# One decoder layer on eight cores: key weights split by quarters, context parts loaded ahead of the last deviations, expert biases by one-hot columns

## The chip, the cores and the metric

The program runs on all 8 cores of one Trainium2 chip, two dies of four cores. Each core computes 2 of the 16 sequences and no core waits for another, but all of them load the same weights and their own context at the same time. The metric is the device time in microseconds of the slowest core. In the profile PE is TensorE's matmul (PEld its weight load), DVE VectorE, ACT ScalarE, POOL GpSimd and SP SyncE; every DMA of this kernel is issued by SP, in one order.

## What is computed

A decoder layer: self-attention with rotary positions and a signed softmax over 56 tokens, a gated cross layer over the tokens and a context of 1500 rows, and a mixture of 16 experts of which 4 are weighed in per token.

```python
x = x + attn(layernorm(x))                      # 16 heads of 128
ln_out = _ln(layernorm(x), ln_w, ln_b)          # cross layer: fp8-rounded q, k, v, qx
core = _gqa(q, k, v)
kx, vx = jnp.split(einsum('bsi,oi->bso', cond, w_kv_x), 2, axis=-1)   # cond: 1500 rows
kx = _ln(kx.reshape(b, sc, g, d), kxln_w, kxln_b)
xout = _gqa(qx, kx, vx)
x = x + catq(core, xout) @ wproj * scale
h = jnp.einsum('mh,eoh->emo', t, w1) + b1[:, None, :]                 # 16 experts
act = a * sigmoid(1.702 * a) * (b + 1.0)
y = jnp.einsum('emi,edi->emd', act, w2) + b2[:, None, :]
x = x + einsum('me,emd->md', G, y)
```

## The kernel before

All 112 token rows of a core (2 sequences of 56) lie on the partitions. Four phases run one after the other, each with a function that returns one instruction list per engine: attention, cross, context, experts. Inside the first three, an engine's list comes from a table of steps with times (`A_...`, `X_...`, `C_...`), sorted by `in_order`; the DMAs have tables of their own (`attention_loads`, `cross_loads`, `context_loads`), so a step's place in the table is its place in that engine's queue. Every engine runs its own list strictly in order and waits on semaphores.

**Splitting into hi and lo.** Products that need more accuracy are made of three matmuls: ACT copies the operand to a rounded type (hi), POOL or DVE subtracts to get lo, and TensorE adds hi*hi, hi*lo and lo*hi.

**Keys of the context.** `KeyUnits` computes the inverse deviation of every context key: 48 units (`k_project`, six matmuls of 512 columns each, line 218) run through attention and cross between the other work. Their weights `wk_raw` come in two halves (4 key heads each), one DMA per half. DVE takes each half's mean off (`key_centre`, lines 545 to 547), ACT makes `wk_hi` (`key_hi`, line 455), DVE makes `wk_lo` (`key_lo`, line 551). Each of these operations covers both 128-row parts of the contraction (KC = 2), so 1024 elements per partition. A unit waits for the whole half and for the context part's lo (`cT_lo_done`) ahead of its first matmul. ACT squares a unit, DVE sums it (line 205), and POOL takes the power. The result goes to memory (`store_rows`, line 238) and comes back spread over 128 partitions (`load_deviations`, line 250, 750 KB per chunk of queries).

**Context phase.** 14 chunks of 128 query rows: scores (line 1385), deviation and maximum on DVE (line 1324), exponential and scaling on ACT (lines 1226, 1233), transposes (line 1393), hi and lo of the weights (lines 1239, 1339), then `mix` (line 1407) against the context itself, whose parts of 375 KB are loaded to `stageC` (line 1182), split by ACT (line 1272) and by POOL (line 1298). `stageC` lies over the buffers `sq` of the key units. At the end come the projection (line 1433) and the residual.

**Expert phase.** Layer norm (DVE, with the power on POOL, line 1582), two transposes of x (line 1645), `x_hi` and `xT` on ACT (lines 1553, 1555), then for every expert a hidden layer (six matmuls of 512 columns, line 1656, plus one for the bias, line 1660), activation, transposes and the output layer (line 1673). The biases `b_raw` are 16 rows of 512, loaded twice (rows 0 and 64; the second copy is for their lo part) into a buffer that POOL zeroes first. The bias matmul's stationary operand is `sel[:, e, :]`, 128 x 112, made by ACT (line 1548) from `sel_rows` (POOL, line 1580). The attention phase adds its biases in the same way (line 625).

In `scalar` of the expert phase the order is: `sel`, the rounded biases `b_r` (line 1550), `x_hi`, `xT`, then the weights of experts 2 and 3 (line 127). In `sync` the biases come after four weight DMAs, behind a wait for POOL's zeroing.

## Time and profile before

| | us |
|---|---|
| three runs | 429.26, 428.83, 416.33 (median 428.83) |
| the profiled execution | 414.97 |
| its longest span (core 1) | 413.2 |
| its shortest span (core 7) | 404.1 |
| TensorE busy on core 1 | 367.8 (89%) |
| chain that ended last: PE, DMA, DVE, ACT, POOL | 59%, 11%, 10%, 8%, 5% |

The profiled execution lasts 414.97 us where its slowest core's span is 413.2, so 1.8 us lie outside of the span. Rows with a duration give the start in us from the span's start, the duration, the engine, the line of the kernel, the operation with its tiles (output `<-` inputs), the shapes, and in brackets how long the engine was idle before it and what released it. A line can be a helper's (line 127 is the hi part and line 134 the lo part of any expert's first weights). A row of a window has the stretch and its length, then the busy time of PE, PEld, DVE, ACT and POOL with the number of instructions, the granted TensorE clock as a share of full speed, the share of time in which the DMA engines were busy, and GB/s.

### The profile page before, as it was taken

How to read it: one execution, taken by the hardware profiler on the slowest of the kernel's cores; microseconds unless marked ns; L12 is line 12 of the kernel's file. 1: busy time of each engine (PE TensorE's matmuls, PEld its weight loads, DVE VectorE, ACT ScalarE, POOL GpSimd, SP SyncE). 2: the span in 40 equal slices, each digit the busy share in tenths (PEclk: the TensorE clock that was granted, in tenths of full speed). 3: DMA queues.
4: the chain of work that ended last, by engine and by line, in shares of the span. 5: the costliest groups of instructions: out<-in, count | busy, mean ns of one | idle time of the engine just before them, and what ended most of it. 6: DMA issues, size and time to landing. Idle time of an engine off the chain costs nothing.

```text
span 413.2 us, 5748 instructions; the slowest of 8 cores (404.1 to 413.2 us)
## 1 busy us (share of the span) xinstructions
PE 367.8 (89%) x1943; PEld 293.7 (71%) x1943; DVE 240.4 (58%) x556; ACT 228.5 (55%) x452; POOL 147.2 (36%) x130
## 2 busy tenths in 40 slices
PE   3599999997999999878698999999999997188997
PEld 1257676875756666666577999997999897166775
DVE  2846757552674767842464366346336575469995
ACT  2434764731858765550876567456655755275652
POOL 1343648465446636700302012001310154355640
PEclk9799999998999999899899999999999999779999
DMA  6936243611652320005599423233650039999200
GB/s 139 346 90 209 46 186 95 234 51 26 144 161 104 103 102 0 2 1 130 124 192 229 142 76 112 76 75 76 190 187 1 29 102 301 300 333 348 75 2 11
DMA packets 21132, 53.20 MB, mean 129 GB/s; under 512 B 2816, under 2 KB 7888, under 8 KB 20976
## 3 DMA queue, kind: packets, MB, share of 16 engines
q1 hardware_dynamic: 21104, 52.84, 43.5%
q8 instruction: 16, 0.26, 0.3%
q14 instruction: 12, 0.10, 0.1%
HBM read 52.62 MB, written 0.21 MB: 128 GB/s over the span
## 4 chain that ended last, share of the span: by engine, by line
PE 59%; DMA 11%; DVE 10%; ACT 8%; POOL 5%; issue 4%; SPq 2%; DVEq 0%; ACTq 0%; POOLq 0%
PE banks L218 12%; PE banks L1407 10%; PE banks L1385 10%; DMA sq<-ctx_dram 6%; PE banks L1656 5%; PE banks L1393 3%; PE banks L955 3%; PE banks L621 3%; PE banks L1673 3%; POOL krs L197 2%; DMA stageT<-ctxT_dram 2%; DMA sq<-w_dram 2%; DMA d_b_raw<-b_dram 2%; PE banks L987 1%; ACT c_P L1226 1%
## 5 line engine op out<-in xcount | busy, mean ns | idle before, releaser
L1339 DVE TENSOR_TENSOR PT_lo<-banks,PT_hi 125x512 fp32r<-125x512 f32 x42 | 27.8, 684 | 37.1 <-ACT PT_hi L1239 37.0
L1239 ACT ACTIVATE PT_hi<-banks 125x512 fp32r<-125x512 f32 x42 | 24.1, 595 | 41.0 <-PE banks L1393 41.0
L1298 POOL TENSOR_TENSOR c_c_lo<-sq,c_c_hi 125x768 fp32r<-125x768 f32 x8 | 14.7, 1842 | 87.0 <-ACT c_c_hi L1272 87.0
L1407 PE MATMUL banks<-PT_hi,c_c_hi 125*128 125x256 f32 (+1 forms) x144 | 44.3, 307 | 0.2 <-issue 0.2
L205 DVE TENSOR_REDUCE kss<-sq 125x4 f32<-125x512 f32 x48 | 32.5, 681 | 18.7 <-ACT sq L179 18.5
L1407 PE MATMUL banks<-PT_lo,c_c_hi 125*128 125x256 f32 (+1 forms) x144 | 43.3, 300 | 0.0
L1407 PE MATMUL banks<-PT_hi,c_c_lo 125*128 125x256 f32 (+1 forms) x144 | 43.3, 300 | 0.0
L179 ACT ACTIVATE sq<-banks 125x512 f32<-125x512 f32 x48 | 28.7, 598 | 22.1 <-PE banks L218 22.1
L197 POOL TENSOR_TENSOR krs<-kss,mhalf 125x16 f32<-125x16 f32 x12 | 35.5, 2962 | 1.0
L1385 PE MATMUL banks<-cT_hi,q_hi 128*128 128x500 f32 x84 | 34.5, 411 | 0.6 <-ACT rows L233 0.6
L1393 PE MATMUL banks<-ident,c_P 128*125 128x128 f32 x168 | 25.4, 286 | 9.1 <-ACT c_P L1233 8.5
L1385 PE MATMUL banks<-cT_hi,q_lo 128*128 128x500 f32 x84 | 33.0, 393 | 0.0
L1385 PE MATMUL banks<-cT_lo,q_hi 128*128 128x500 f32 x84 | 32.9, 392 | 0.0
L1393 PEld LDWEIGHTS banks<-ident,c_P 128*125 128x125 f32 x168 | 22.8, 194 | 12.7 <-ACT c_P L1233 11.3
L1233 ACT ACTIVATE c_P<-c_P,c_rsum 128x500 f32<-128x500 f32 x42 | 28.4, 705 | 3.2 <-DVE c_rsum L1334 3.2
L1324 DVE CUSTOM_DVE_ANT_0 c_P<-banks,inv_dev 128x1500 f32<-128x1500 f32 x12 | 20.6, 1720 | 13.6 <-PE banks L1385 13.6
L1407 PEld LDWEIGHTS banks<-PT_hi,c_c_hi 125*128 125x128 f32 x144 | 27.2, 189 | 0.7 <-issue 0.4
L1407 PEld LDWEIGHTS banks<-PT_lo,c_c_hi 125*128 125x128 f32 x144 | 27.3, 190 | 0.5
L1407 PEld LDWEIGHTS banks<-PT_hi,c_c_lo 125*128 125x128 f32 x144 | 27.3, 189 | 0.0
L621 PE MATMUL banks<-w,a_xT 128*112 128x512 f32 x48 | 25.9, 667 | 1.0 <-DMA w<-w_dram 1.0
L218 PE MATMUL banks<-wk_hi,PT_hi 128*125 128x512 f32 x48 | 22.6, 471 | 2.0 <-POOL PT_lo L186 2.0
L218 PE MATMUL banks<-wk_hi,cT_hi 128*125 128x512 f32 x48 | 20.4, 424 | 4.4 <-DVE wk_lo L551 4.4
(297 smaller groups left out, 922.2 us busy)
## 6 DMA issues: line engine op xcount, KB each, us to landing
w<-w_dram SPq DMA_DIRECT2D x24, 512.0 KB, 6.4
d_w_raw<-w_dram SPq DMA_DIRECT2D x8, 512.0 KB, 9.1
d_w<-w_dram SPq DMA_DIRECT2D x16, 256.0 KB, 9.7
stageT<-ctxT_dram SPq DMA_DIRECT2D x15, 250.0 KB, 7.8
sq<-ctx_dram SPq DMA_DIRECT2D x8, 375.0 KB
stageT<-proj_w_dram SPq DMA_DIRECT2D x9, 256.0 KB, 5.1
spare<-attn_wo_dram SPq DMA_DIRECT2D x4, 512.0 KB, 6.6
sq<-w_dram SPq DMA_DIRECT2D x4, 512.0 KB, 10.5
```

The source lines that it names most:

```text
L179: act.activation(k.sq[u % 4], k.p_keys[u % 2][0:TT_C], ACT.Square, scale=float(D) ** -0.5).then_inc(k.k_squared, 1)
L197: pool.tensor_tensor(out, sums, half, ALU.pow).then_inc(k.k_powed, 1)
L205: dve.tensor_reduce(out, k.sq[u % 4], AX_X, ALU.add).then_inc(k.k_summed, 1)
L218: ins = pe.matmul(k.p_keys[u % 2][0:TT_C].rearrange("p g e -> p (g e)"), x[:, kc, t0:t0 + TT_C], w[:, kc, half * CH:(half + 1) * CH], star ...
L621: pe.matmul(k.pj[n % 2], xT[:, kc, :], k.w[n % NW][:, kc, :], start=kc == 0, stop=False)
L1233: act.mul(at, at, rsum[:, i % 4:i % 4 + 1]).then_inc(scaled, 1)
L1239: act.activation(k.PT_hi[0:TT_C, SLOT_OF[i], 4 * r:4 * r + 4, :], turned_at(i, r), ACT.Copy).then_inc(PT_hi_done, 1)
L1339: dve.tensor_tensor(k.PT_lo[0:TT_C, at[0], at[1], :], turned_at(i, r), k.PT_hi[0:TT_C, at[0], at[1], :].bitcast(F32), ALU.subtract).then_i ...
L1385: ins = pe.matmul(scores(i)[:, t, :], x[:, kc, b, m * QR:(m + 1) * QR], c[:, kc, :], start=n == 0, stop=n == len(terms) - 1)
L1393: ins = pe.transpose(turned_at(i, r)[:, a, :], P[i % 2][:, j * TT_C:(j + 1) * TT_C], k.ident[:])
L1407: ins = pe.matmul(mixed_at(n, kc), c[:, j, kc * 128:(kc + 1) * 128], p[0:TT_C, slots(n), j, :], start=j == 0 and t == 0, stop=j == NT_C - ...
L1656: pe.matmul(ph[e % NPH][:], x[:, kc, :], w[e % R1][:, kc, :], start=n == 0, stop=False)
```

## The change

Three edits and new tables.

1. **Quarters.** `key_centre`, `key_hi` and `key_lo` now work on a quarter (one half of the columns, one of the two contraction parts, 512 elements per partition). The first unit of each half waits matmul by matmul for the quarter and the context part that it reads.
2. **Context parts.** The first two `stageC` loads move from the context phase into `sync` of the cross phase, ahead of the last `store_rows`, behind a wait for the last sum of the key units.
3. **Biases.** `sel` and `sel_rows` are gone. `hot` (48 x 16, made once on POOL at the start) serves both phases; a bias matmul's stationary operand is one column of it, repeated 112 times. `LO_ROW` is 32, the buffers have 48 rows. In the expert phase `b_raw` is loaded three times (rows 0, 16, 32) ahead of the weights of experts 2 and 3, without a zeroing; `b_r` and its lo part come ahead of `x_hi` on ACT and ahead of the layer norm's power on POOL, ACT converts expert 2's weights ahead of `x_hi`, and the bias matmul is the first of an expert instead of the last; those of experts 0 to 3 stand ahead of the first hidden layer.
4. **Tables.** Nearly all numbers of the step tables are new.

```diff
 def project(self, pe, u):
-        pe.wait_ge(k.cT_lo_done, n + 1)
-        if u < UNITS_N:
-            pe.wait_ge(k.wk_lo_done, half + 1)
+        first_of_half = u < UNITS_N and tile == 0
+        if not first_of_half:
+            pe.wait_ge(k.cT_lo_done, n + 1)
...
         for i, (x, w, kc) in enumerate(terms):
+            if first_of_half:
+                pe.wait_ge(k.wk_lo_done if w is k.wk_lo else k.wk_hi_done, KC * half + kc + 1)
+                pe.wait_ge(k.cT_lo_done if x is lo else k.cT_hi_done, n + 1)
...
-A_CONTEXT = {"key_centre": (-5.7, -0.43), "key_hi": (-0.86, 1.43), "key_lo": (-1.71, 2.86)}
+A_CONTEXT = {"key_centre": (-5.8, -5.78, -0.45, 1.2), "key_hi": (-1.67, -0.15, 1.05, 1.47), "key_lo": (-1.81, -1.66, 2.8, 2.86)}
...
                 if step == "store":
+                    if n == B - 1:
+                        sp.wait_ge(k.k_summed, NU)
+                        for p in range(2):
+                            sp.dma_start(k.stageC[p], k.d_ctx[0, :, PC * p:PC * (p + 1), :]).then_inc(k.c_loaded[p], 16)
                     keys.store_rows(sp, n)
...
 def expert_phase, sync
             sp.wait_ge(k.mixed, MIX_STEPS * len(GROUPS))
+            for row in (0, E, LO_ROW):
+                sp.dma_start(b_raw[row:row + E, :], k.d_b1).then_inc(b_loaded, 16)
             load_w1(sp, k, EARLY)
...
-                    sp.wait_ge(b_zeroed, 2)
-                    for row in (0, LO_ROW):
-                        sp.dma_start(b_raw[row:row + E, :], k.d_b1).then_inc(b_loaded, 16)
                     sp.wait_ge(k.projected_out, 1)
 scalar
-            act.wait_ge(sel_done, 2)
-            act.activation(sel[:], sel_rows[:].unsqueeze(2).to_broadcast([128, E, T2]), ACT.Copy).then_inc(sel_ready, 1)
-            act.wait_ge(b_loaded, 64)
+            act.wait_ge(b_loaded, 32 + 48)
             act.activation(b_r[:], b_raw[:], ACT.Copy).then_inc(b_copied, 1)
+            upper(EARLY)
             act.wait_ge(x_turned, 3)
 gpsimd
-            pool.wait_ge(k.out_done, len(GROUPS))
-            pool.memset(b_raw[:], 0.0).then_inc(b_zeroed, 1)
-            pool.wait_ge(k.projected_out, 1)
-            pool.tensor_tensor(sel_rows[:], k.ident[:, 0:E], k.ident[:, LO_ROW:LO_ROW + E], ALU.add).then_inc(sel_done, 1)
+            pool.wait_ge(b_copied, 1)
+            pool.wait_ge(k.w1_lo_done[0], EARLY)
+            pool.tensor_tensor(b_r[LO_ROW:], b_raw[LO_ROW:], b_r[LO_ROW:].bitcast(F32), ALU.subtract).then_inc(b_ready, 1)
+            pool.wait_ge(b_ready, 2)
             pool.wait_ge(k.ln_var, 3)
             pool.tensor_tensor(rstd[:], ve[:], k.mhalf[0:T2, 0:2], ALU.pow).then_inc(k.ln_rstd, 1)
 tensor
+            def hidden_bias(e):
+                pe.matmul(ph[e % NPH][:], k.hot[:, e:e + 1].to_broadcast([HOT, T2]), b_r[:], start=True, stop=False)
```

How the queues stand now, at the three places that matter. First DVE at the start of the attention phase (`spare_52` holds the raw key weights, `a_w_mean` their means, `tok` the rotated tokens). Before, and then after the change:

```order
L545 TENSOR_REDUCE a_w_mean<-spare_52 128x8
L546 TENSOR_SCALAR a_w_mean<-a_w_mean 128x8
L547 TENSOR_TENSOR spare_52<-spare_52,a_w_mean 128x2x512
L551 TENSOR_TENSOR wk_lo<-spare_52,wk_hi 128x2x512
L545 TENSOR_REDUCE a_w_mean<-spare_52 128x8
L546 TENSOR_SCALAR a_w_mean<-a_w_mean 128x8
L547 TENSOR_TENSOR spare_52<-spare_52,a_w_mean 128x2x512
L567 TENSOR_TENSOR tok<-spare_51,tables 112x512
```

```order
L550 TENSOR_TENSOR spare_52<-spare_52,a_w_mean 128x512
L548 TENSOR_REDUCE a_w_mean<-spare_52 128x4
L549 TENSOR_SCALAR a_w_mean<-a_w_mean 128x4
L550 TENSOR_TENSOR spare_52<-spare_52,a_w_mean 128x512
L554 TENSOR_TENSOR wk_lo<-spare_52,wk_hi 128x512 x2
L548 TENSOR_REDUCE a_w_mean<-spare_52 128x4
L549 TENSOR_SCALAR a_w_mean<-a_w_mean 128x4
L550 TENSOR_TENSOR spare_52<-spare_52,a_w_mean 128x512
L570 TENSOR_TENSOR tok<-spare_51,tables 112x512
```

Both quarters of the first half are centred, then their two lo parts follow; only one quarter of the second half now stands ahead of the first `tok`.

Second, SP where the cross phase hands over to the context phase (`sq` is the buffer of the context parts, `inv_dev` of the deviations, `stageT` and `c_stage` of the transposed context of the second sequence). Before, and then after:

```order
L238 DMA deviation_rows<-rows 96x125
L250 DMA inv_dev_49<-deviation_rows 80x1500
L250 DMA inv_dev_49<-deviation_rows 48x1500
L1182 DMA sq<-ctx_dram 125x768 x3
L250 DMA inv_dev_50<-deviation_rows 64x1500 x2
L1185 DMA stageT<-ctxT_dram 128x2x250 x3
L250 DMA inv_dev_49<-deviation_rows 48x1500
L250 DMA inv_dev_49<-deviation_rows 80x1500
L1185 DMA c_stage<-ctxT_dram 128x2x250
L1182 DMA sq<-ctx_dram 125x768
```

```order
L788 DMA sq<-ctx_dram 125x768 x2
L241 DMA deviation_rows<-rows 96x125
L253 DMA inv_dev_49<-deviation_rows 80x1500
L253 DMA inv_dev_49<-deviation_rows 48x1500
L1192 DMA stageT<-ctxT_dram 128x2x250
L1189 DMA sq<-ctx_dram 125x768
L253 DMA inv_dev_50<-deviation_rows 64x1500 x2
L1192 DMA stageT<-ctxT_dram 128x2x250
L253 DMA inv_dev_49<-deviation_rows 48x1500
L253 DMA inv_dev_49<-deviation_rows 80x1500
L1192 DMA stageT<-ctxT_dram 128x2x250
L1189 DMA sq<-ctx_dram 125x768
```

Two context parts went ahead of the row store; the third stands one DMA further back, and the loads of the transposed context are spread.

Third, POOL at the start of the expert phase (`d_b_r` the rounded biases, `d_rstd` the layer norm's power, the others lo parts of expert weights). Before, and then after:

```order
L134 TENSOR_TENSOR q_lo<-sq,q_hi 128x512 x2
L1577 MEMSET d_b_raw 128x512
L1580 TENSOR_TENSOR d_sel_rows<-ident 128x16
L1582 TENSOR_TENSOR d_rstd<-d_ve,mhalf 112x2
L1586 TENSOR_TENSOR d_b_r<-d_b_raw,d_b_r 64x512
```

```order
L134 TENSOR_TENSOR q_lo<-sq,q_hi 128x512 x2
L1581 TENSOR_TENSOR d_b_r<-d_b_raw,d_b_r 16x512
L1584 TENSOR_TENSOR d_rstd<-d_ve,mhalf 112x2
L134 TENSOR_TENSOR q_lo<-w_raw_late_5_53,q_hi 128x512
L134 TENSOR_TENSOR PT_lo<-w_raw_late_5_54,PT_hi 128x512
```

The zeroing and `sel_rows` are gone and the biases' lo part stands ahead of the power.

## Rows read from the trace of the kernel before

**Rows 1.** Cores: span from first to last instruction, mean granted TensorE clock.
```profile
core 1: 413.2 us, clock 0.967
core 2: 411.7 us, clock 0.963
```

**Rows 2.** Core 1, two stretches of the context phase, busy us per engine.
```profile
186.00:227.00 41.00, 33.58 (x178) 28.28 (x179) 18.10 (x35) 23.26 (x36) 7.03 (x4) 0.96 0.77 168
227.00:323.00 96.00, 95.08 (x592) 88.39 (x592) 46.11 (x95) 55.02 (x91) 11.21 (x8) 1.00 0.35 101
```

**Rows 3.** Core 1, timeline of the start: key weights and first unit.
```profile
12.51 0.62 ACT L172 ACTIVATE cT_hi<-stageT 128x500 fp32r<-128x500 f32 x1 [6.06 <-DMA stageT<-ctxT_dram]
13.04 1.06 ACT L455 ACTIVATE wk_hi<-spare 128x1024 fp32r<-128x1024 f32 x1
...
14.12 1.32 DVE L551 TENSOR_TENSOR wk_lo<-spare,wk_hi 128x1024 fp32r<-128x1024 f32 x1 [1.12 <-ACT wk_hi L455]
...
15.59 0.76 PE L218 MATMUL banks<-wk_hi,cT_hi 128*125 128x512 f32 x1 [4.40 <-DVE wk_lo L551]
```

**Rows 4.** Core 1, a window of the first unit (columns as rows 2).
```profile
16.00:18.00 2.00, 2.00 (x6) 1.50 (x6) 1.93 (x4) 0.62 (x1) 0.74 (x2) 0.50 1.00 379
```

**Rows 5.** First unit and cross phase's first matmul: core 5, core 7; core 1.
```profile
14.33 0.76 PE L218 MATMUL banks<-wk_hi,cT_hi 128*125 128x512 f32 x1 [3.79 <-DVE wk_lo L551]
113.86 0.59 PE L955 MATMUL banks<-w,b_xq 128*112 128x512 f32 x1
...
12.74 0.76 PE L218 MATMUL banks<-wk_hi,cT_hi 128*125 128x512 f32 x1 [2.96 <-DVE wk_lo L551]
111.64 0.59 PE L955 MATMUL banks<-w,b_xq 128*112 128x512 f32 x1
...
115.86 0.59 PE L955 MATMUL banks<-w,b_xq 128*112 128x512 f32 x1
```

**Rows 6.** Core 1, timeline around the start of the context phase.
```profile
171.79 0.68 DVE L205 TENSOR_REDUCE kss<-sq 125x4 f32<-125x512 f32 x1
...
187.15 11.84 SPq L1182 DMA_DIRECT2D sq<-ctx_dram  x3
...
192.53 0.21 DVE L1330 TENSOR_SCALAR c_ebias<-qb,c_mx 128x1 f32<-128x1 f32 x1
...
195.90 0.84 ACT L1272 ACTIVATE c_c_hi<-sq 125x768 fp32r<-125x768 f32 x1 [10.10 <-DMA sq<-ctx_dram]
...
199.26 2.07 PE L1393 MATMUL banks<-ident,c_P 128*125 128x128 f32 x8 [4.82 <-ACT c_P L1233]
...
224.55 0.84 ACT L1272 ACTIVATE c_c_hi<-sq 125x768 fp32r<-125x768 f32 x1 [2.47 <-DMA sq<-ctx_dram]
```

**Rows 7.** Core 1, the last part of that stage (columns as rows 2).
```profile
210.00:227.00 17.00, 14.88 (x94) 12.94 (x94) 8.23 (x16) 12.03 (x19) 3.37 (x2) 1.00 0.98 215
```

**Rows 8.** Core 1, start of the expert phase, by engine POOL, DVE, ACT, PE.
```profile
350.77 2.97 POOL L134 TENSOR_TENSOR q_lo<-sq,q_hi 128x512 fp32r<-128x512 f32 x2 [2.03 <-ACT q_hi L127]
...
354.33 0.72 POOL L1582 TENSOR_TENSOR d_rstd<-d_ve,mhalf 112x2 f32<-112x2 f32 x1
...
356.48 0.43 DVE L1595 TENSOR_TENSOR x<-x,d_xh 112x256 f32<-112x256 f32 x1
356.94 1.29 DVE L134 TENSOR_TENSOR q_lo<-sq,q_hi 128x512 fp32r<-128x512 f32 x2
...
361.54 0.63 ACT L1550 ACTIVATE d_b_r<-d_b_raw 128x512 fp32r<-128x512 f32 x1 [5.43 <-DMA d_b_raw<-b_dram]
...
362.71 1.19 PE L1656 MATMUL banks<-q_hi,d_x_hi 128*112 128x512 f32 x2 [6.27 <-ACT d_x_hi L1553]
```

**Rows 9.** The same place: core 2's first hidden layer, then core 7's POOL and DVE.
```profile
360.88 0.77 PE L1656 MATMUL banks<-q_hi,d_x_hi 128*112 128x512 f32 x1 [4.19 <-ACT d_x_hi L1553]
...
350.85 1.26 POOL L1586 TENSOR_TENSOR d_b_r<-d_b_raw,d_b_r 64x512 fp32r<-64x512 f32 x1 [1.36 <-ACT d_b_r L1550]
350.92 1.48 DVE L1595 TENSOR_TENSOR x<-x,d_xh 112x256 f32<-112x256 f32 x1
```

156 lines of the change are left out of this document (76 added, 80 removed).

## Prediction

> **What bounds the kernel now.** I read the list of cores first: the time is core 1's span of 413.2 us [rows 1], and the profiled execution lasts 414.97 us, so 1.77 us lie around the span. Then the windows by stage. Between 227 and 323 us TensorE is busy for 95.08 of 96 us [rows 2]; there only less matmul work would help, and the change removes none. So what can be won stands where TensorE waits, and I looked for the largest waits of TensorE on core 1 and asked of each what ended last.
>
> There are three. At the start the first key unit waits 4.40 us for the lo part of the key weights [rows 3], and TensorE then runs at a clock of 0.50, the 1.2 GHz level [rows 4]. In the first 41 us of the context phase TensorE is busy for 33.58 us, so 7.4 us are idle [rows 2]; the largest piece is the 4.82 us ahead of the first transposes. ACT was ready to exponentiate when DVE had the bias, at 192.74 (192.53 + 0.21), but its queue stood at the hi part of the first context part, which had waited 10.10 us for its DMA [rows 6]. At the start of the expert phase the first hidden layer waits 6.27 us, because ACT's queue stood 5.43 us at the biases, whose DMA was still under way, and `x_hi` is behind them [rows 8]. All three edits aim at these waits, so I price them one by one.
>
> **Start, by quarters.** Nothing is removed: the same elements are centred, rounded and subtracted, in pieces of half the size. The first context part is rounded at 12.51 and the hi part of the weights begins at 13.04, 1.06 us for a half [rows 3], so a quarter is about 0.53 us and the first matmul may go at 13.6 instead of 15.59. DVE's lo part costs 1.32 us for a half, so about 0.66 a quarter: 14.3 and 14.9. The last matmul of the unit then goes shortly after 14.9 and the unit is complete at about 15.6. Before, six matmuls filled a window of 2.00 us at the low clock [rows 4], so the unit that began at 15.59 was complete a little after 18. That is 2.5 us. Does an early start last? The other cores say so: core 5 had its first unit at 14.33 and reached the cross phase at 113.86, core 1 at 15.59 and 115.86 [rows 3, 5], so 1.3 us became 2.0; core 7, at 12.74, reached it at 111.64, 4.2 us ahead of core 1. I take 2.5; the bounds are 0 (another wait takes it) and 4.2. The added instructions (two more reductions, means, subtractions, hi and lo parts) lie on DVE and ACT while these wait for the first loads. The weights of the second chunk now stand ahead of the second half's key weights in SP's queue, and the rotation of the first tokens stands behind one quarter of that half on DVE: what is late next is that quarter.
>
> **Context parts.** The last sum of the key units ends at 172.5 (171.79 + 0.68); behind it the two loads go out some 14 us earlier than at 187.15 [rows 6]. The wait that it adds to SP delays only the row store, which needs TensorE's and ACT's later work anyway. ACT can then round the first part while the first scores run, and exponentiate at 192.74 instead of 196.74 (195.90 + 0.84): 4.0 us, and TensorE's wait of 4.82 shrinks to about 0.8. Next, SP stood 11.84 us in three issues, as the third waits for the first part's lo [rows 6]; now this part is done before, and the DMAs behind it, which filled 0.98 of the time from 210 to 227 [rows 7], start up to 10 us earlier. ACT's later wait of 2.47 us for the fourth part at 224.55 [rows 6] goes with it; I count 1.0 for it, as TensorE has other work in a part of that time. Together 5.0. The bounds are 2.0 (the transfers still set the end of this stage) and 7.4 (all of its idle time).
>
> **Biases.** With the biases loaded ahead of the weights of experts 2 and 3, ACT is free when the transposes are there. What ends last then is DVE's lo part of expert 0: DVE began it at 356.94, 1.29 for two, so it was there at 357.6, against the hidden layer's 362.71 [rows 8]. The new order costs something here. POOL finishes the lo parts of experts 0 and 1 at 353.74 (350.77 + 2.97) and then makes the biases' lo part, 1.26 us by core 7's row, before the power, so this starts at 355.0 instead of 354.33 [rows 8, 9]: 0.7 us on the path of the layer norm. And POOL's lo part of expert 2 may now run beside DVE's short operations behind the power. On core 7 such an operation took 1.48 us beside POOL, on core 1 the same one 0.43 alone [rows 8, 9], so 1.05 for one block. I take half a block, 0.5: the hidden layer starts at 357.6 + 0.7 + 0.5 = 358.8, 3.9 us earlier. But core 2 is only 1.5 us behind core 1 in its span [rows 1], and its first hidden layer stood at 360.88 [rows 9]; it gains 1.8 less and becomes the slowest, at 411.7 - 2.1 = 409.6 where core 1 would be at 409.3. So this edit is worth 3.6 us of the longest span at most; I take 3.0 and the bounds 1.0 and 4.4.
>
> The four bias matmuls that go ahead of the first hidden layer lie in TensorE's wait; behind it the chain through gates and activation on DVE has to be waited for all the same, so I count nothing. The other twelve cost what they cost before, as they move the same 512 columns. Dropping `sel` and the zeroing takes work from ACT and POOL in their idle time: nothing. The other table numbers swap neighbours in the queues; I count them at nothing, with 1.5 us either way in the range.
>
> **Sum.** 2.5 + 5.0 + 3.0 = 10.5 us, and 414.97 - 10.5 = 404.5 us. This is against the profiled execution; the median of the runs shown, 428.83 us, lies 3.3% above it, their fastest, 416.33, only 0.3%.
>
> **A rule of the skill on the shared port.** The sentences above price POOL beside DVE by one row, 1.48 against 0.43. The Trainium skill (SBUF: State Buffer, "SBUF: two separate sides") says that DVE and GpSimd share a port pair that one instruction holds to its end while the other blocks fully. The row on core 7 agrees: 1.48 us beside an operation of 1.26. By this rule the loss is whole blocks, not half of one, and the place is the layer norm's chain; that is the second rival.
>
> **Rivals.**
> The middle stays bound by transfers: the DMA share was 0.98 in the last 17 us [rows 7] and only 0.75 MB of the stage is moved out. Against it speaks that SP stood still for 11.84 us before. Then the middle gives 2.0: 2.5 + 2.0 + 3.0 = 7.5, 407.5 us. Chance 0.20.
> POOL blocks the layer norm: two whole blocks of 1.05 instead of half a block, 1.6 us more on every core, so 404.5 + 1.6 = 406.1 us. For it: expert 2's hi part is now made before `x_hi`, so POOL can start right behind the power. Chance 0.10.
> The change doesn't do what it says: the early start is taken back by the reordered attention queues, and the biases' DMA still lands late behind expert 0's and 1's weights. Then 412 to 415 us. Chance 0.08.
> Slower: the low clock lasts. The first unit now comes with gaps between its matmuls, and TensorE may stay at 1.2 GHz where it rose to full speed soon after 20 us before. Work at half the clock costs half of the time spent there. To eat 10.5 us and make the kernel slower, the low level would have to last 21 us longer, to beyond 40 us. Against it: TensorE waits less than before, and core 1 fell to 0.50 [rows 4] after its wait of 4.40 us [rows 3]. The Trainium skill (TensorE: Matmul & The Clock Gate, "Part 1: The HAM clock gate") calls the low level the default that sustained activity releases, which fits the order of things in those two rows. Time then 415 to 418 us, chance 0.04.
>
> **How the numbers follow.** The forecast has the rest, 0.58. The range reaches down to all upper bounds together (4.2 + 7.4 + 4.4 = 16.0, 399 us) and up over the case without a gain (415) to the slower one, 418 us; that leaves out less than 2 in 10. A measurement of this kernel tells about 2% from no change; 2% below 414.97 is 406.7 us. Most of the forecast (0.48 of 0.58), most of the port's case (0.06), and a third of the case with bound transfers (0.07) lie below it: faster 0.61. Slower by 2% is over 423 us, a clock that stays low even longer: 0.03. Within 2%: 0.36.
>
> **What would show it.** In the changed kernel's profile: the first key unit before 14 us on core 1 and complete by 16, with no window at 0.50 behind it; the cross phase's first matmul near 113.4; ACT's first hi part of the context before 190 with no DMA wait, TensorE's wait ahead of the first transposes under 1.5 us, and no wait of ACT at the fourth part; the biases' hi part before the transposes of x, and about 3.0 us between these transposes and the first hidden layer on every core. I would be wrong if SP's new wait for the key units held back the row store, if a core's first hidden layer waited for something that none of these steps names, or if the idle time came back as waits for DVE or POOL in the attention phase.

## The result and the profile after

| | before | after |
|---|---|---|
| median of 20 runs | 427.04 | 411.90 |
| ratio of undisturbed runs | | 0.9957, 95% interval 0.9938 to 0.9976 |
| the profiled execution | 414.97 | 413.41 |
| its longest span | 413.2 (core 1) | 411.6 (core 3) |

The medians mislead, because more of the runs of the kernel before were slowed by a lower clock on a die; the ratio leaves those out. The change makes the kernel 0.43% faster, 1.8 us of 415, where I forecast 10.5.

The list of cores of the changed kernel, against [rows 1]:

```profile
core 1: 406.5 us, clock 0.979
core 3: 411.6 us, clock 0.979
core 7: 406.8 us, clock 0.979
```

Core 1 is 6.7 us shorter, core 7 2.7 us longer. To see where each microsecond went I took six marks from the timelines of all eight cores: the first matmul of the first key unit, the first of the cross phase, the first context score, the last mix, the last projection, and the first hidden layer. The table gives the time between marks, as a mean over the eight cores (each core's own difference, summed and divided by eight); the last column is the slowest core of each kernel.

| stretch (us, mean of 8 cores) | before | after | after minus before | slowest core: 1 before, 3 after |
|---|---|---|---|---|
| start to first key unit | 14.9 | 12.7 | -2.2 | 15.6, 13.2 |
| to the first cross matmul | 99.7 | 101.5 | +1.9 | 100.3, 102.4 |
| cross phase | 69.3 | 68.6 | -0.8 | 70.2, 68.6 |
| context, first score to last mix | 155.8 | 151.7 | -4.0 | 156.9, 152.5 |
| to the last projection | 10.7 | 11.0 | +0.3 | 9.3, 11.9 |
| to the first hidden layer | 7.7 | 7.2 | -0.5 | 10.5, 7.0 |
| first hidden layer to the end | 50.8 | 55.5 | +4.7 | 50.5, 56.0 |

All three waits that I aimed at have shrunk. The start, against [rows 3], on core 1, rows of TensorE in the timeline:

```profile
11.20 0.49 PE L221 MATMUL banks<-wk_hi,cT_hi 128*125 128x512 f32 x1 [1.01 <-ACT wk_hi L458]
12.61 0.62 PE L221 MATMUL banks<-wk_lo,cT_hi 128*125 128x512 f32 x1 [0.91 <-DVE wk_lo L554]
...
14.35 0.63 PE L221 MATMUL banks<-wk_hi,cT_lo 128*125 128x512 f32 x1
```

The context's start on core 3, against [rows 6]: ACT's hi part of the first part has no DMA wait, and the first transposes wait 0.94 us instead of 4.82 (core 1) or 4.01 (core 3 of the kernel before):

```profile
183.78 0.83 ACT L1279 ACTIVATE c_c_hi<-sq 125x768 fp32r<-125x768 f32 x1
184.13 0.46 PE L1392 MATMUL banks<-cT_hi,q_hi 128*128 128x500 f32 x1 [0.56 <-ACT rows L236]
...
195.05 1.20 PE L1400 MATMUL banks<-ident,c_P 128*125 128x128 f32 x7 [0.94 <-ACT c_P L1240]
```

The experts' start on core 3, against [rows 8]: the biases' hi part stands at 345.60 without a wait, and from the transposes to the hidden layer it is 2.5 us on every core:

```profile
345.60 0.61 ACT L1552 ACTIVATE d_b_r<-d_b_raw 48x512 fp32r<-48x512 f32 x1
...
351.55 1.26 POOL L134 TENSOR_TENSOR q_lo<-w_raw_late,q_hi 128x512 fp32r<-128x512 f32 x1
351.70 1.26 DVE L276 TENSOR_SCALAR d_xn<-x,d_rstd,d_shift 112x256 f32<-112x256 f32 x1
353.07 0.64 PE L1643 MATMUL banks<-ident,d_xn 112*128 112x112 f32 x2 [4.09 <-DVEq L298]
353.64 2.05 PE L1647 MATMUL banks<-d_b_r,hot 48*112 48x512 f32 x4
355.61 1.20 PE L1659 MATMUL banks<-q_hi,d_x_hi 128*112 128x512 f32 x2
```

But the expert phase behind it takes 56.0 us instead of 50.5, and the attention phase 1.9 us more. TensorE's steady rhythm in the experts shows it. First its matmuls, then its weight loads, changed kernel, core 3:

```profile
373.97 0.48 PE L1647 MATMUL banks<-d_b_r,hot 48*112 48x512 f32 x1
374.38 0.71 PE L1659 MATMUL banks<-PT_hi,d_x_hi 128*112 128x512 f32 x2
374.93 0.63 PE L1659 MATMUL banks<-PT_lo,d_x_hi 128*112 128x512 f32 x2
...
376.05 1.03 PE L1673 MATMUL banks<-d_w,d_aT 128*112 128x256 f32 x4
377.01 0.48 PE L1647 MATMUL banks<-d_b_r,hot 48*112 48x512 f32 x1
```

```profile
373.96 0.17 PEld L1647 LDWEIGHTS banks<-d_b_r,hot 48*112 48x112 f32 x1 [0.34 <-issue]
374.37 0.27 PEld L1659 LDWEIGHTS banks<-PT_hi,d_x_hi 128*112 128x112 f32 x2 [0.24 <-issue]
...
377.00 0.17 PEld L1647 LDWEIGHTS banks<-d_b_r,hot 48*112 48x112 f32 x1 [0.34 <-issue]
```

From one bias matmul to the next it is 377.01 - 373.97 = 3.04 us. The kernel before, in rows not shown so far, has its output layers 383.63 - 380.95 = 2.68 us apart:

```profile
380.95 1.03 PE L1673 MATMUL banks<-d_w,d_aT 128*112 128x256 f32 x4
...
383.21 0.39 PE L1660 MATMUL banks<-d_b_r,d_sel 128*112 128x512 f32 x1
...
383.63 0.59 PE L1673 MATMUL banks<-d_w,d_aT 128*112 128x256 f32 x2
```

Two gaps per expert stand out: the load of the bias's own weights starts 0.34 us after the load ahead of it has ended, and the next one again 0.24 us late. In the kernel before neither load has such a gap. From 2.68 to 3.04 us it is 0.36 us per expert, and for the twelve experts behind the first four 12 x 0.36 = 4.3 us.

### The profile page after: what moved, and what is told of

Its sections match the earlier page's. It is cut to its first block, busy times and chain, and to the rows that moved or that the text cites. A ratio compares the mean times of both kernels' runs of the same rounds, so it can differ in the third digit from the quotient of the medians.

```text
span 411.6 us, 5763 instructions; the slowest of 8 cores (406.5 to 411.6 us)
## 1 busy us (share of the span) xinstructions
PE 376.6 (91%) x1943; PEld 291.5 (71%) x1943; DVE 248.3 (60%) x564; ACT 227.0 (55%) x452; POOL 142.1 (35%) x128
## 4 chain that ended last, share of the span: by engine, by line
PE 68%; DVE 15%; ACT 5%; POOL 5%; issue 4%; DMA 2%; SPq 0%; DVEq 0%; POOLq 0%; ACTq 0%
PE banks L1414 15%; PE banks L1392 11%; PE banks L221 10%; PE banks L1659 6%; PE banks L1400 4%; PE banks L624 4%; PE banks L962 3%; PE banks L1673 3%; POOL krs L197 2%; DMA spare<-ctx_wk_dram 2%; PE banks L1647 2%; ACT c_P L1233 2%; DVE c_P L1331 1%; DVE kss L205 1%; PE banks L1425 1%
## 5 line engine op out<-in xcount | busy, mean ns | idle before, releaser
L1305 POOL TENSOR_TENSOR c_c_lo<-sq,c_c_hi 125x768 fp32r<-125x768 f32 x8 | 14.9, 1868 | 78.4 <-ACT c_c_hi L1279 78.4
L1233 ACT ACTIVATE c_P<-c_P,c_ebias 128x1500 f32<-128x1500 f32 x14 | 21.7, 1550 | 13.7 <-DVE c_ebias L1337 13.7
L1400 PE MATMUL banks<-ident,c_P 128*125 128x128 f32 x168 | 24.2, 278 | 4.7 <-ACT c_P L1240 3.4
L624 PE MATMUL banks<-w,a_xT 128*112 128x512 f32 x48 | 24.8, 641 | 0.4 <-ACT a_xT L455 0.4
```

Of the source, the lines that this page charges most:

```text
L624: pe.matmul(k.pj[n % 2], xT[:, kc, :], k.w[n % NW][:, kc, :], start=kc == 0, stop=False)
L1233: act.activation(P[i % 2][:], P[i % 2][:], ACT.Exp, scale=SCALE, bias=ebias[:, i % 2:i % 2 + 1], accum_out=esum[:, i % 4:i % 4 + 1]).then_ ...
L1400: ins = pe.transpose(turned_at(i, r)[:, a, :], P[i % 2][:, j * TT_C:(j + 1) * TT_C], k.ident[:])
```

## The experiments

In the four runs of the first group only the expert phase's bias matmul and what feeds it differ from the changed kernel: e2_rows128 and e3_sel128 load the biases eight times instead of three, e1_contig48 and e3_sel128 add one ACT operation that makes the contiguous operand `sel`. All ratios, with their 95% intervals, are to the kernel before on the same chip, which takes about 415 us there, so 0.01 is 4.15 us. "Period" is the time from one expert's bias matmul to the next one's.

### Rows, repeated column, or place?

**e1_contig48**: 48 rows, contiguous operand.

```diff
+            act.activation(sel[:], k.hot[:].bitcast(F32).unsqueeze(2).to_broadcast([HOT, E, T2]), ACT.Copy).then_inc(sel_ready, 1)
-                pe.matmul(ph[e % NPH][:], k.hot[:, e:e + 1].to_broadcast([HOT, T2]), b_r[:], start=True, stop=False)
+                pe.matmul(ph[e % NPH][:], sel[:, e, :], b_r[:], start=True, stop=False)
```

> The changed kernel with the expert phase's stationary operand of the bias matmul made contiguous again (48 rows x 16 x 112, one ACT operation of about 2 us behind the biases' hi part), still 48 rows. Theory R (rows): the changed kernel's expert period is 3.05 us against 2.73 before because a matmul of 48 rows beside matmuls of 128 rows cannot have its weights loaded under the matmul ahead of it, nor the next one's under it; then nothing changes here, the period stays 3.05 and a step from the bias matmul to the next stays about 0.41 us, time 411 to 413 us. Theory B (broadcast): the repeated reading of one column makes the weight load slow or bare; then the step falls to 0.23 us, the period to 2.73, and the time to about 408 us (12 x 0.32 = 3.8 us less). Theory V (other engines bound the longer period): nothing changes in either.

Measured 0.9938 (0.9898 to 0.9979), 412.23 us. The period stays at 3.05 us (bias matmuls at 381.95 and 385.00 on core 4). The repeated column is not the cause.

**e2_rows128**: 128 rows, repeated column.

```diff
-            for row in (0, E, LO_ROW):
+            for row in range(0, 128, E):
-                pe.matmul(ph[e % NPH][:], k.hot[:, e:e + 1].to_broadcast([HOT, T2]), b_r[:], start=True, stop=False)
+                pe.matmul(ph[e % NPH][:], k.hot[:, e:e + 1].to_broadcast([128, T2]), b_r[:], start=True, stop=False)
```

> The changed kernel with the one-hot column and the biases widened to 128 rows in the expert phase (the rows from 48 on are zero in the column; the biases are loaded 8 times instead of 3), the column still read as a repeated one. Theory R (rows): the weight loads are hidden again, the step from the bias matmul to the next is 0.23 us instead of 0.41, the period 2.73 instead of 3.05, the time about 408 us (12 x 0.32 = 3.8 us less than the changed kernel). Theory B (broadcast): all stays at 0.41, 3.05 and 411 to 413 us. Theory V (other engines bound the period): the step falls to 0.23 but the period stays at 3.05, TensorE waits in its place, and the time stays.

Measured 0.9802 (0.9735 to 0.9869), 406.4 us. TensorE's matmuls and loads on core 1:

```profile
381.08 0.58 PE L1647 MATMUL banks<-d_b_r,hot 128*112 128x512 f32 x1
381.50 0.62 PE L1659 MATMUL banks<-q_hi,d_x_hi 128*112 128x512 f32 x2
381.97 0.63 PE L1659 MATMUL banks<-q_lo,d_x_hi 128*112 128x512 f32 x2
...
383.09 1.03 PE L1673 MATMUL banks<-d_w,d_aT 128*112 128x256 f32 x4
383.77 0.58 PE L1647 MATMUL banks<-d_b_r,hot 128*112 128x512 f32 x1
```

```profile
381.06 0.18 PEld L1647 LDWEIGHTS banks<-d_b_r,hot 128*112 128x112 f32 x1
381.27 0.41 PEld L1659 LDWEIGHTS banks<-q_hi,d_x_hi 128*112 128x112 f32 x2
...
383.74 0.18 PEld L1647 LDWEIGHTS banks<-d_b_r,hot 128*112 128x112 f32 x1
```

The period is 2.69 us and no load is late. The step from the bias matmul to the next that I named as a sign stays 0.42, though, and isn't 0.23: this is the first matmul behind the output layer. What went are 0.28 us ahead of it (0.96 from the output layer to the bias matmul, now 0.68) and 0.08 behind it (0.55 for the next two matmuls, now 0.47). Theory R holds by its period and its time; that sign was badly chosen.

**e3_sel128**: 128 rows and a contiguous operand.

```diff
+        sel = sb("sel", [128, E, T2], F32R)
-                pe.matmul(ph[e % NPH][:], k.hot[:, e:e + 1].to_broadcast([HOT, T2]), b_r[:], start=True, stop=False)
+                pe.matmul(ph[e % NPH][:], sel[:, e, :], b_r[:], start=True, stop=False)
```

> As the run with 128 rows, and the stationary operand contiguous too (128 x 16 x 112), so the expert phase's bias matmul is that of the kernel before, with the early loads and the early place of the changed one. Theories R and B both expect a period of 2.73 us and about 408 us here; only theory V (VectorE, ScalarE or the order with the bias matmul first bounds the period) expects 3.05 us and 411 to 413 us.

Measured 0.9801 (0.9763 to 0.9839), the same as with the repeated column: bias matmuls at 380.14, 382.82 and 385.51 on core 5. No other engine bounds the period.

**e4_last**: 48 rows, but last of its expert from expert 4 on.

```diff
-                if e >= NPH:
-                    hidden_bias(e)
+                if e >= NPH:
+                    ins = hidden_bias(e, True)
```

> The changed kernel with the bias matmul of experts 4 to 15 last of its expert, as before, still 48 rows and a repeated column. If the place of the matmul matters (it is now the first of a group and stands behind the output layer, whose operands are f32), the period falls from 3.05 toward 2.73 us and the time to about 408 us. Theory R (rows) expects no gain: the two bare weight loads only move, period 3.05, 411 to 413 us; in this place the load behind the bias matmul is that of the transposes (0.18 us instead of 0.17).

Measured 0.9930 (0.9906 to 0.9954), period 3.01 us (380.88 and 383.89 on core 1). The place is worth 0.03 us per expert.

### The attention phase, and which row counts

**e5_rows_both**: e2_rows128, and 112 rows in the attention phase's twelve bias matmuls; the rows from 48 on are zero.

```diff
-                    pe.matmul(k.pj[n % 2], k.hot[:, n:n + 1].to_broadcast([HOT, T2]), b_r, start=False, stop=True).then_inc(k.projected, 1)
+                    pe.matmul(k.pj[n % 2], k.hot[0:T2, n:n + 1].to_broadcast([T2, T2]), b_r, start=False, stop=True).then_inc(k.projected, 1)
```

> The changed kernel with 128 rows in the expert phase's bias matmul (as the second run) and 112 rows in the attention phase's twelve (the one-hot column's and the biases' rows from 48 on are zero), columns still repeated. Theory R (a matmul of 48 rows leaves its own and the next weight load bare): from the first key unit to the first cross matmul the changed kernel takes 101.5 us on the mean of the cores, the kernel before 99.7; this run takes 99.5 to 99.9, and the time falls by 1.5 to 2.5 us below that of the second run (407.5): 405 to 406. Rival O (the new order of the attention queues took back the gain of the start): it stays at 101.5 us and at 407 to 407.6 us.

Measured 0.9742 (0.9701 to 0.9783), 403.41 us, with e9_bias_ahead (0.9743) the lowest ratio here, and faster than both kernels of the case. The stretch from the first key unit to the cross phase is 98.3 us on the mean, and the first cross matmul comes at 111.2 instead of 114.2: the twelve matmuls of 48 rows cost 3.1 us there, 0.26 each. The traces show the same price at each of them: from the matmul ahead of a bias matmul to the one behind it (start to start, the middle value over all cores from 30 us on) it is 0.93 us in the changed kernel and 0.67 here. Its expert phase takes 49.8 us.

**e10_rows64_80**: the same kernel, 64 rows in the experts, 80 in attention.

```diff
-k.hot[0:T2, n:n + 1].to_broadcast([T2, T2]), b_r,
+k.hot[0:80, n:n + 1].to_broadcast([80, T2]), b_r[0:80],
-k.hot[:, e:e + 1].to_broadcast([128, T2]), b_r[:]
+k.hot[0:64, e:e + 1].to_broadcast([64, T2]), b_r[0:64]
```

> The same kernel with 64 rows in the expert phase's bias matmul and 80 rows in the attention phase's (rows cut from the same zero-padded operands, so the result is the same). It asks which row counts leave the weight loads bare. If 64 rows behave as 48 do, the expert period is 3.05 us again (against 2.69) and the expert phase 4 to 6 us longer; if only fewer rows than 64 are dear, it stays at 2.69. If 80 rows behave as 112, the stretch from the first key unit to the first cross matmul stays at 98.3 us; if they behave as 48, it is 101.5 us.

Measured 0.9856 (0.9796 to 0.9916). In the experts 64 rows behave like 48: the period is 3.05 us. In attention 80 rows behave like 112: the stretch is 98.5 us, and from the matmul ahead of a bias matmul to the one behind it is 0.67 us. Each of the two counts was tried in one phase only. The groups of the bias's weight loads on core 3, by line and shape (busy time and mean ns, then the idle time ahead of them and what ended it); the changed kernel, this one, and e5_rows_both:

```profile
L1647 PEld LDWEIGHTS banks<-d_b_r,hot 48*112 48x112 f32 x16 | 3.1, 203 | 4.7 <-issue 4.5
```

```profile
L1647 PEld LDWEIGHTS banks<-d_b_r,hot 64*112 64x112 f32 x16 | 3.1, 199 | 4.7 <-issue 4.5
```

```profile
L1647 PEld LDWEIGHTS banks<-d_b_r,hot 128*112 128x112 f32 x16 | 3.2, 209 | 1.1 <-issue 0.4
```

The load itself takes the same 0.2 us in all three; its lateness is what differs, 4.7 against 1.1 us over 16.

**e14_rows48**: the kernel before, with only the rows of its bias matmuls cut.

```diff
-LO_ROW = 64
+LO_ROW, HOT = 32, 48
-                    pe.matmul(k.pj[n % 2], sel[:, n, :], b_r, start=False, stop=True).then_inc(k.projected, 1)
+                    pe.matmul(k.pj[n % 2], sel[0:HOT, n, :], b_r[0:HOT], start=False, stop=True).then_inc(k.projected, 1)
-                pe.matmul(ph[e % NPH][:], sel[:, e, :], b_r[:], start=False, stop=True).then_inc(hidden, 1)
+                pe.matmul(ph[e % NPH][:], sel[0:HOT, e, :], b_r[0:HOT], start=False, stop=True).then_inc(hidden, 1)
```

> The kernel before with only the rows of its bias matmuls cut from 112 and 128 to 48 in both phases (the biases' lo copy moved from row 64 to row 32; same instructions, same order, same contiguous operand). If the rows are the whole cause, this kernel is slower than before by what widening them gave back: 2.5 us in the attention phase (first unit to first cross matmul 102 us instead of 99.7) and 4 to 6 us in the expert phase (a period of 3.05 instead of 2.73 us, and a second stretch at the low clock): 421 to 423 us where before is 415, ratio 1.015 to 1.02. If it comes out within 2 us of before, the cost needs another part of the change as well.

Measured 1.0189 (1.0125 to 1.0254), 422.93 us: 7.8 us more for reading fewer rows, with the same instructions in the same order (the lo copy of the biases moves from row 64 to row 32). The first cross matmul comes 2.7 us later, and the expert phase takes 55.2 us on the mean instead of 50.8. The second fall of the clock that I expected there came on none of its eight cores. The same group of its core 3 and of the kernel before:

```profile
L1660 PEld LDWEIGHTS banks<-d_b_r,d_sel 48*112 48x112 f32 x16 | 2.9, 180 | 6.6 <-issue 6.6
```

```profile
L1660 PEld LDWEIGHTS banks<-d_b_r,d_sel 128*112 128x112 f32 x16 | 2.9, 183 | 1.0
```

### The parts alone, on the kernel before

**e6_quarters**: the quarters' code and their row of the table (`A_CONTEXT`).

> The kernel before with the quarters of the key weights alone (its centring, hi and lo parts in the changed kernel's places of the table, all other numbers as before, all bias matmuls as before). By the prediction's first term the first unit starts some 2 us earlier and the cross phase's first matmul comes 2.5 us earlier (bounds 0 to 4.2). Theory R leaves that term standing, since no 48-row matmul is here: 1.5 to 2.5 us less than before. Rival O: the gain is taken back inside the attention phase, since the rotation of the first tokens now stands behind a quarter, 0 to 0.5 us.

Measured 0.9985 (0.9960 to 1.0009). The first unit starts 1.4 us earlier on the mean (13.5 against 14.9), and the first cross matmul stands at 114.56 in both. Rival O is right here: the early start is used up inside the attention phase. A part of it goes at once: inside the first unit TensorE now waits 0.56 to 1.57 us, by core, for a lo part.

**e7_parts**: the first two context loads ahead of the last row store.

```diff
+                        for p in range(2):
+                            sp.dma_start(k.stageC[p], k.d_ctx[0, :, PC * p:PC * (p + 1), :]).then_inc(k.c_loaded[p], 16)
-C_CONTEXT_LOADS = (-0.4, 0.08, 0.13,
+C_CONTEXT_LOADS = (0.13,
```

> The kernel before with only the first two context parts loaded ahead of the last row store. By the prediction's second term 5.0 us less (bounds 2.0 and 7.4); the two traces compared give 2.2 to 6.2 us by core between the first context score and the last mix, so I expect 3 to 5 us there. The rival that transfers still bound this stage expects 2.0 us or less. At the expert phase's start the DMA queue is as before, so that the biases' late load may take up to 1 us of it back: 411 to 413 us against 415 in the same call.

Measured 0.9855 (0.9830 to 0.9881), 6.0 us. The context stretch takes 150.8 us on the mean instead of 155.8, and 151.0 instead of 156.8 on core 2, which is the slowest here. This is the prediction's middle term of 5.0, and a microsecond more. But not all of it is the waits that the prediction counted. Core 1 from its first context score to its last mix, with a window behind the wait of 4.82 us; first the kernel before (two rows), then this one:

```profile
186.05:342.90 156.85, 147.54 (x923) 135.09 (x924) 77.19 (x150) 90.34 (x148) 24.79 (x16) 0.99 0.45 116
199.00:202.00 3.00, 2.74 (x11) 2.57 (x12) 0.86 (x2) 2.30 (x5) 0.00 (x0) 0.50 0.20 42
```

```profile
182.79:333.33 150.54, 145.92 (x924) 133.88 (x924) 77.14 (x150) 90.18 (x148) 24.88 (x16) 1.00 0.44 119
```

TensorE's idle time falls from 9.3 to 4.6 us, and its busy time by 1.6 us for the same matmuls, because the granted clock no longer falls. On the mean of the cores the idle time falls by 3.0 us (7.8 to 4.8) and the rest of the 4.9 us is the clock: behind the wait ahead of the first transposes it fell on all eight cores of the kernel before, and here on none.

**e8_biases**: the expert phase of e3_sel128, early biases with 128 contiguous rows.

> The kernel before with only the expert phase of the third run (biases loaded ahead of the weights of experts 2 and 3, their hi and lo parts early, bias matmul first of its expert, but 128 contiguous rows as before). By the prediction's third term 3.0 us less (bounds 1.0 and 4.4), the layer norm's start and the first hidden layer 2.5 to 3 us apart on every core: 411 to 412.5 us against 415. The rival that POOL's added work ahead of the power blocks the layer norm expects 1.4 us or less.

Measured 0.9980 (0.9954 to 1.0005), 0.8 us where the term says 3.0, so by its size it lies on the rival's side (1.4 or less). Six cores come from the last projection to the hidden layer in 6.4 to 6.5 us, but core 1 takes 10.0 and core 7 9.4. Core 1:

```profile
350.53 1.06 ACT L127 ACTIVATE q_hi<-sq 128x1024 fp32r<-128x1024 f32 x1 [2.20 <-DMA sq<-w_dram]
...
354.53 1.26 POOL L1579 TENSOR_TENSOR d_b_r<-d_b_raw,d_b_r 16x512 fp32r<-16x512 f32 x1
...
355.87 0.69 POOL L1582 TENSOR_TENSOR d_rstd<-d_ve,mhalf 112x2 f32<-112x2 f32 x1
...
356.79 1.42 DVE L273 TENSOR_SCALAR d_xn<-x,d_rstd,d_shift 112x256 f32<-112x256 f32 x1
```

Expert 0's weights come late, POOL's lo parts with them, the biases' lo part behind these, and the layer norm's power last: it starts at 355.87, where [rows 8] has 354.33. Then `d_xn` takes 1.42 us beside POOL. On this core, with the old DMA queue, the edit moves the wait from ACT to POOL.

**e11_tables**: the new tables alone.

```diff
-A_POWER_LAG = 6.02
+A_POWER_LAG = 4.41
...
-C_PROJECT = ((5, 15.41, 16.19), (11, 18.19, 20.04))
+C_PROJECT = ((5, 14.89, 16.4), (11, 19.6, 20.78))
```

> The kernel before with the changed kernel's step tables alone, except those that only fit its edits (the quarters' own row and the list of context loads). The run with quarters alone moved the first unit 1.4 us earlier on the mean and left the first cross matmul where it was (114.6), while with the new tables and wide bias matmuls it comes 98.3 us behind the first unit instead of 99.7 (before) and 101.1 (quarters alone). If the new order of the attention queues is what keeps the early start, it shows alone as well: 98.3 us for that stretch and 1.4 us less in all. If it only fits together with the quarters: 99.7 us and no change, 0.998 to 1.002 of before.

Measured 0.9894 (0.9861 to 0.9926): 4.4 us from numbers that I had counted at nothing. The first cross matmul comes 2.7 us earlier (111.84 against 114.56) although the first unit does not, and the cross phase takes 68.6 us instead of 69.3, while the context takes 157.1 instead of 155.8. The place is one wait of TensorE late in the attention phase. The kernel before, core 1, its POOL and TensorE rows, not shown so far, and windows behind it:

```profile
97.16 1.15 POOL L186 TENSOR_TENSOR PT_lo<-stageT,PT_hi 128x500 fp32r<-128x500 f32 x1
```

```profile
98.37 0.50 PE L218 MATMUL banks<-wk_hi,PT_hi 128*125 128x512 f32 x1 [2.00 <-POOL PT_lo L186]
```

```profile
98.00:101.00 3.00, 2.63 (x9) 2.12 (x10) 1.13 (x4) 0.60 (x1) 1.01 (x2) 0.80 0.33 85
101.00:104.00 3.00, 3.00 (x10) 2.23 (x10) 0.76 (x2) 1.09 (x3) 0.00 (x0) 0.63 0.00 0
```

and with the new tables, core 2:

```profile
95.71 0.50 PE L218 MATMUL banks<-wk_hi,PT_hi 128*125 128x512 f32 x1 [0.34 <-POOL PT_lo L186]
```

```profile
98.00:101.00 3.00, 3.00 (x17) 2.34 (x16) 1.82 (x4) 1.97 (x5) 0.76 (x1) 1.00 0.09 18
```

The wait falls from 2.00 to 0.34 us. POOL's queue has the same operations in the same order there; with the new tables their run begins 1.0 us earlier on the mean (84.2 instead of 85.2 us) and TensorE arrives 0.7 us later (95.8 instead of 95.0). So TensorE goes on only 1.0 us earlier (96.1 instead of 97.0), and most of the 2.7 us is the clock: behind the wait it fell in the kernel before on all eight cores (their lowest window of 3 us from 95 to 104 has 0.50 to 0.67), to the 1.2 GHz level for a part of the time, and with the new tables it is 1.00 on all eight.

**e13_power**: one number of these.

```diff
-A_POWER_LAG = 6.02
+A_POWER_LAG = 4.41
```

> The kernel before with one number changed: the lag of POOL's power in the attention phase, 6.02 to 4.41, so that in POOL's queue the powers of the key units stand one step earlier among the work on the scores. The tables alone took the first cross matmul from 96.5 us behind the first unit, against 99.7 before, and the row of the kernel before shows TensorE waiting 2.00 us at 98.37 for POOL's lo part of a context part, which stood behind three powers of 2.93 us, while POOL had been idle 9.73 us before them; with the new tables the wait is 0.34. Theory P: this one number is most of the tables' gain in the attention phase: that wait falls to 0.4 us or less and the stretch to 97 to 98.2 us, the time by 1.3 to 2.5 us. Rival: the gain is spread over many numbers, and this one alone gives less than 0.5 us.

Measured 0.9962 (0.9922 to 1.0001). The wait is still there (2.00 us, at 98.86 on core 1), and the first cross matmul moves by 0.4 us. Theory P falls: the gain needs more of the numbers. POOL's queue at that place has the same order with this number as without it. Which numbers do it, stays open. The run prices the clock, though. On cores 1 and 4 it did not fall behind the same wait of 2.00 us, and from there they reach the cross phase in 16.0 us; core 0, where it fell, needs 17.6. The length of the stretch was a poor sign as well, since it shrinks when the first unit comes late (15.6 here).

**e15_halves**: e5_rows_both with the key weights in halves again.

> The run with 128 and 112 rows (ratio 0.974) with the key weights in halves again, as before, with the old numbers of these steps; all other edits and tables stay. The quarters alone on the kernel before gave 0.6 us at most. If they are worth as little here, this comes out at 0.974 to 0.977 of before and the first cross matmul at 111.1 to 111.9 us; if the new tables are what lets the early start through, it is 2 us slower (0.979) and the first cross matmul at 113.

Measured 0.9763 (0.9647 to 0.9880), too wide to tell. In the profiled executions the first cross matmul stands at 111.9, against 111.2 in e5_rows_both, but also against 111.8 and 111.7 in e9_bias_ahead and e12_lo_after below, whose attention phase is that of e5_rows_both. So with the new tables the quarters give between 0.1 and 0.8 us, no more than executions of one attention phase differ, of the 2 us or so that the first unit gains (12.9 to 13.6 against 15.2).

### Two attempts at more

**e9_bias_ahead**: the four bias matmuls ahead of the transposes of x.

```diff
+            pe.wait_ge(k.ln_var, 3)
+            pe.wait_ge(b_ready, 2)
+            for e in range(NPH):
+                hidden_bias(e)
             pe.wait_ge(normed, 3)
```

> The run with 128 and 112 rows (402.3 to 404.4 us, ratio to before 0.974), and the four bias matmuls of experts 0 to 3 moved ahead of the two transposes of x, behind a wait for the layer norm's variances. In the changed kernel they stand between the transposes and the first hidden layer and take 2.05 us at the low clock on every core, and the first hidden layer starts right at their end (355.61 behind 353.07 on core 3). If they are what ends last there, the distance from the transposes to the first hidden layer falls from 2.14 toward 1.2 us (the first hi part of x is ready about 0.7 us behind the transposes, its lo part later) and the time by 0.5 to 1 us. If VectorE's lo part of expert 0 ends as late, nothing comes of it: TensorE waits for that instead.

Measured 0.9743 (0.9696 to 0.9790), no gain. From the last projection to the hidden layer it takes 7.2 us on the mean, as in e5_rows_both. This is the second of the two outcomes expected: the four matmuls did lie in a wait.

**e12_lo_after**: the biases' lo part behind the power on POOL.

```diff
             pool.tensor_tensor(rstd[:], ve[:], k.mhalf[0:T2, 0:2], ALU.pow).then_inc(k.ln_rstd, 1)
             pool.wait_ge(k.ln_rstd, 3)
+            pool.wait_ge(b_copied, 1)
+            pool.wait_ge(k.w1_lo_done[0], EARLY)
+            pool.tensor_tensor(b_r[LO_ROW:HOT], b_raw[LO_ROW:HOT], b_r[LO_ROW:HOT].bitcast(F32), ALU.subtract).then_inc(b_ready, 1)
```

> The run with 128 and 112 rows, with POOL's lo part of the biases (1.26 us) behind the layer norm's power instead of ahead of it. The prediction priced this edit's cost on the layer norm at 0.7 us plus half a block of the shared port (0.5). If POOL's queue is late at the power, the transposes of x come up to 1.3 us earlier and the time falls by 0.5 to 1 us; but the four bias matmuls then wait for the lo part, which ends 1.3 us behind the power, and VectorE's normalising operation (0.43 alone, 1.42 beside POOL in the run with the biases' edit alone) meets it on the port: then nothing or a loss of up to 1 us.

Measured 0.9762 (0.9709 to 0.9814), no gain. The same stretch is 7.2 to 7.3 us on every core, instead of 6.6 to 8.2: it evens the cores and helps none of the fast ones.

## Why the prediction was wrong

**The failed step: "The other twelve cost what they cost before, as they move the same 512 columns."** They do not. A bias matmul of 48 rows costs 0.32 to 0.36 us more in the experts than one of 128 rows, and 0.26 in attention, where the change cut twelve more of them that the prediction does not mention at all. On the changed kernel this is 0.9957 - 0.9742 = 0.0215 of 415, 8.9 us; alone on the kernel before it is 7.8 us. By the parts, it is 3.1 us in attention, 4.3 in the experts, and 1.7 of clock on the cores of the next paragraph. I looked at what the matmul streams and not at the shape of its neighbours. With e10_rows64_80, 64 rows are dear in the experts and 80 are not in attention, so the turn lies between 64 and 80 if both phases behave alike.

Why few rows are dear was not measured, but a rule fits. The Trainium skill (TensorEngine Tiling (Array Packing), "Key Properties") says that a change of the tiling mode drains TensorE, and its "Available Configurations" lists tiles of 64 rows apart from those of 128 rows. The traces fit both: 48 and 64 rows are dear between matmuls of 128 and 80, 112 and 128 are not, and a late load stands on both sides of the odd matmul. That such a change of mode takes place here is my reading; no run shows it. If it does, one pair of changes costs the 0.26 to 0.36 us above.

**A second cost of the same edit: the clock.** In the expert phase the granted clock falls a second time on five of the eight cores. Windows of core 3 of the changed kernel, and of core 1 of e2_rows128:

```profile
356.00:358.00 2.00, 2.00 (x6) 1.38 (x6) 0.41 (x1) 0.00 (x0) 1.54 (x1) 0.50 1.07 246
...
364.00:366.00 2.00, 0.94 (x5) 0.45 (x4) 1.97 (x3) 0.01 (x1) 1.29 (x1) 1.00 1.00 334
366.00:368.00 2.00, 1.77 (x6) 0.98 (x5) 1.86 (x6) 1.37 (x3) 0.00 (x0) 0.60 1.00 332
368.00:370.00 2.00, 2.00 (x8) 1.43 (x7) 1.90 (x4) 0.66 (x2) 1.40 (x1) 0.55 1.07 285
```

```profile
364.00:366.00 2.00, 1.36 (x6) 1.00 (x7) 1.90 (x5) 0.68 (x3) 0.07 (x1) 1.00 1.07 317
366.00:368.00 2.00, 2.00 (x11) 1.47 (x10) 1.91 (x5) 1.29 (x3) 0.99 (x1) 1.00 0.93 315
```

Those five cores need 56.0 to 56.2 us from the first hidden layer to the end, the other three 54.3 to 54.5, so the fall costs 1.7 us. Of the four kernels with 48 or 64 rows and early biases (the changed one, e1_contig48, e4_last, e10_rows64_80) 22 of 32 cores show it; of the six wide ones (e2, e3, e5, e9, e12, e15) 7 of 48. Few rows alone don't bring it: in e14_rows48, with late biases, no core shows a second fall, though on three the first one lasts longer. Why it comes was not tested further.

**Start, forecast 2.5.** The early start itself came (2.2 us on the mean, the first unit complete at 15.0 on core 1). The low clock still came with it but ended sooner on core 1, where the kernel before runs at 0.50 in [rows 4] and up to 20 us:

```profile
14.00:16.00 2.00, 2.00 (x5) 1.17 (x5) 0.85 (x2) 0.20 (x1) 0.30 (x1) 0.50 0.99 333
16.00:18.00 2.00, 2.00 (x5) 0.62 (x4) 1.93 (x5) 1.53 (x3) 0.00 (x0) 0.94 1.02 388
```

What failed is the answer to "Does an early start last?": I read it off cores that differ in more than their first unit. The quarters alone bring 0.0 us to the cross phase, with the new tables 0.1 to 0.8. That the first cross matmul of core 1 stands at 113.48, where I had named 113.4, is luck: on the mean of the cores the mark moved by 0.3 us only (114.6 to 114.2), as the tables gained 2.7 us and the narrow bias matmuls took 3.1, and core 1 was early in this execution.

**Tables, forecast nothing within 1.5.** They give 4.4 us alone. The wait of 2.00 us for POOL was in the trace of before, behind powers of 2.93 us in POOL's queue, and so was the fall of the clock behind it. The new numbers shift that run of operations against TensorE's work without changing its order. I had listed the largest waits and priced only the edits with a name.

**Context parts, forecast 5.0.** Right in place and close in size: alone they give 6.0 us, and the rival with transfers as the bound is out. The terms were less right. I counted 5.0 us of waits; TensorE's idle time in the context fell by 3.0 on the mean, partly because a wait of about 1.0 us ahead of later transposes remains. The other 1.9 of the 4.9 us are the clock, which I had not priced. That the sum fits is in part luck.

**Experts' start, forecast 3.0.** From the last projection to the hidden layer core 1 goes from 10.5 to 8.1 us, where I had 6.6, and the cores that had no such wait, at 6.4 to 6.5 before, now take 6.9 to 7.1. Alone it gives 0.8 us. The rival on the port is partly right: `d_xn` took a whole block on core 3, 1.26 us beside POOL's 1.26, against 0.41 for its like behind it. I had half a block.

**The sum.** By the ratios of the parts alone: quarters 0.6, context parts 6.0, biases 0.8, tables 4.4, together 11.8 us, of which e5_rows_both, the change with wide bias matmuls, shows 10.7. The intervals of the quarters and of the biases both take in no change at all. The forecast of 10.5 is close to that by luck: the tables stand in for the quarters and the biases. The narrow matmuls take back 8.9, and 1.8 remain. None of my rivals named this; "slower, low clock lasts" came nearest in kind, with the wrong place and cause.

## What to carry to other kernels

Before an operand is trimmed, compare its shape with those of its neighbours in the queue: a matmul of 48 or 64 rows among matmuls of 128 cost here 0.26 to 0.36 us more each, and filling up with zero rows (to 128 in the experts, to 80 or 112 in attention) gave that back at no cost that showed. A wait of TensorE costs more than its length where the clock falls behind it, so a short list of the waits of the kernel before, each asked "does any moved number shift the queue that ends it?" and "does the clock fall behind it?", is worth more than a price for the named edits alone. And judge a part by the time of a later mark that all cores share, not by the length of a stretch whose start moves too.

## What the runs showed of the hardware

- The weight load of a matmul with 48 or 64 rows takes the same 0.2 us as with 128, but starts late, and so does the next one; reading one column 112 times (e2_rows128) costs the same as 112 separate columns (e3_sel128): 0.9802 and 0.9801.
- One wait of 2.00 us was followed by a lower clock on all eight cores of the kernel before. It isn't certain that it follows: cores 1 and 4 of e13_power waited the same 2.00 us and kept 1.00 in the windows from 95 to 104. Where it came it cost about 1.6 us (17.6 against 16.0 us to the cross phase).
- At the start of the context phase such a fall (between 181 and 189 us) splits the cores of the changed kernel: on those where it happens, first score to last mix takes 152.5 us, on the others 151.0, four of each.
